# Score matmuls of two heads in separate 64-row halves of TensorE, and a new order within a slot

### What does this kernel compute?

```python
qk = jnp.einsum('bhqd,bhkd->bhqk', q, k)
qk = qk / jnp.float32(np.sqrt(s))
p = jax.nn.softmax(qk, axis=-1)
mask = jnp.triu(jnp.ones((s, s), dtype=p.dtype), k=0)
p = p * mask
z = jnp.einsum('bhqk,bhkd->bhqd', p, v)
```

### Which lines change?

Each head of a pair now has its own 64-row half: 48 rows of products and, behind them, two rows for the maximum. k_rows holds pairs instead of single heads and needs no zeros. The matmuls of head 0 read partitions from 0 and those of head 1 partitions from 64. In a slot, both maximum matmuls come first, then the two transposed score matmuls, then the half sum step, then other matmuls. Before, the half sum step stood between the two maximum matmuls (or at the slot's end in one slot of 16), and the transposed scores came after the other matmuls.

```diff
-ROWS_ALL = 2 * ROWS
-ROWS_M = ROWS_ALL + 4
+ROWS_M = ROWS + 2
+TILE = 64
...
-        k_rows = [sb(f"k_rows{n}", [P, H, S], BF16) for n in range(2)]
+        k_rows = [sb(f"k_rows{n}", [P, PAIRS, S], BF16) for n in range(2)]
...
                 for hp in range(2):
-                    h = 2 * pair + hp
-                    last = nc.tensor.matmul(scoresT[s % 2][:, hp, :], k_rows[b.buf][0:ROWS_M, h, kt * P:(kt + 1) * P],
-                                            q_rows[b.buf][0:ROWS_M, pair, :], start=True, stop=True)
+                    r = TILE * hp
+                    last = nc.tensor.matmul(scoresT[s % 2][:, hp, :],
+                                            k_rows[b.buf][r:r + ROWS_M, pair, kt * P:(kt + 1) * P],
+                                            q_rows[b.buf][r:r + ROWS_M, pair, :], start=True, stop=True)
                 last.then_inc(sm["scoresT_ready"], 1)
...
-                nc.tensor.matmul(max_bank(b, u, hp), q_rows[b.buf][0:ROWS_ALL, pair, qt * P:(qt + 1) * P],
-                                 k_rows[b.buf][0:ROWS_ALL, 2 * pair + hp, :], start=True, stop=True
+                r = TILE * hp
+                nc.tensor.matmul(max_bank(b, u, hp), q_rows[b.buf][r:r + ROWS, pair, qt * P:(qt + 1) * P],
+                                 k_rows[b.buf][r:r + ROWS, pair, :], start=True, stop=True
                                  ).then_inc(sm["scores_ready"], 1)
...
                 for s in range(UNITS):
                     if units_of_max(i, s):
-                        max_unit(*units_of_max(i, s), 0)
-
-                    late = s % 16 == LAG
-                    if step_of(i, s) and not late:
+                        for hp in range(2):
+                            max_unit(*units_of_max(i, s), hp)
+                    if has(i, "attend"):
+                        score_unit(i, s)
+                    if step_of(i, s):
                         sum_step(*step_of(i, s))
-                    if units_of_max(i, s):
-                        max_unit(*units_of_max(i, s), 1)
...
-                    if has(i, "attend"):
-                        score_unit(i, s)
-                    if step_of(i, s) and late:
-                        sum_step(*step_of(i, s))
```

More of the change, by code:

```diff
@@ L132, in build @@
         exponents = sb("exponents", [P, 3, T])
-        one_rows = sb("one_rows", [4, 2, S], BF16)
+        one_rows = sb("one_rows", [2, PAIRS, S], BF16)
         w_nat = sb("w_nat", [P, 3, D])
@@ L196, in build @@
         o_sb = sb("o_sb", [P, T, D])
-        names = """weights_in ff_in consts_set ident_set ident_made ones_made one_rows_set one_rows_made one_rows_in
-            k_zeroed values_zeroed w_transposed w_copied bv_done abs_done abs_summed thr_done neg_done
+        names = """weights_in ff_in consts_set ident_set ident_made ones_made one_rows_made one_rows_in
+            values_zeroed w_transposed w_copied bv_done abs_done abs_summed thr_done neg_done
             tern_done diff_done ternary_done ffT_done ffT_copied""".split()
@@ L278, in _ @@
             for n in range(2):
-                for pair in range(PAIRS):
-                    sp.dma_start(k_rows[n][ROWS_ALL:ROWS_M, 2 * pair:2 * pair + 2, :], one_rows[:, :, :]
+                for hp in range(2):
+                    sp.dma_start(k_rows[n][TILE * hp + ROWS:TILE * hp + ROWS_M, :, :], one_rows[:, :, :]
                                  ).then_inc(sm["one_rows_in"], DMA)
@@ L290, in shift_out @@
                 for hp in range(2):
-                    r = ROWS_ALL + 2 * hp
+                    r = TILE * hp + ROWS
                     sp.dma_start(q_rows[b.buf][r:r + 2, 4 * g:4 * g + 4, :],
@@ L334, in body @@
                     wait(sp, sm["scoresT_ready"], i, UNITS, UNITS, setup)
-                    if prep.reg is None and prep.offset < 2:
-                        sp.wait_ge(sm["k_zeroed"], prep.offset + 1)
                     for which, rows in ((0, q_rows), (1, k_rows)):
                         for hp in range(2):
[L339 to L342, removed]
+                            sp.dma_start(rows[prep.buf][TILE * hp:TILE * hp + ROWS, :, :],
                                          part_dram[which].rearrange("(r hp) k q -> hp k r q", hp=2)[hp]
@@ L385, in score_unit @@
                     pe.wait_ge(sm["ffT_copied"], 1)
-                    pe.wait_ge(sm["one_rows_in"], DMA * 2 * PAIRS)
+                    pe.wait_ge(sm["one_rows_in"], DMA * 4)
                     wait(pe, sm["max_done"], b, 2 * UNITS, 2 * LEAD)
@@ L679, in _ @@
         def _(dve):
-            def setup_rows():
-                for n in range(2):
-                    nc.vector.memset(k_rows[n][0:ROWS_ALL, :, :].bitcast(F32), 0.0).then_inc(sm["k_zeroed"], 1)
             def setup_ff():
@@ L867, in body @@
                                                     ).then_inc(sm["xs_done"], 1)
-                            if prep.reg is None and prep.offset == 0:
-                                setup_rows()
                         if s == 29:
@@ L887, in _ @@
             nc.gpsimd.memset(ones[:, :], 1.0).then_inc(sm["ones_made"], 1)
-            nc.gpsimd.memset(one_rows[:, :, :], 1.0).then_inc(sm["one_rows_set"], 1)
+            nc.gpsimd.memset(one_rows[:, :, :], 1.0).then_inc(sm["one_rows_made"], 1)
             pool.wait_ge(sm["ident_set"], 2)
@@ L892, in _ @@
                                         pattern=[[-1, P]], channel_multiplier=1).then_inc(sm["ident_made"], 1)
[L894 to L899, removed]
             pool.wait_ge(sm["consts_set"], 1)
```

### What did one profiled run look like?

One profiled execution on the slowest core, in us unless ns is written; L12 is line 12 of the kernel. 1 busy time (PEld: TensorE's weight loads), 2 busy tenths in 40 slices (PEclk: granted clock), 3 DMA queues, 4 the chain that ended last, 5 costly groups with the idle time before them and its releaser, 6 DMA issues.

```text
span 1223.3 us, 28679 instructions
## 1 busy us (share of the span) xinstructions
PE 1094.7 (89%) x8941; PEld 443.6 (36%) x8941; DVE 904.8 (74%) x2010; ACT 846.9 (69%) x1234; POOL 699.0 (57%) x1275
## 2 busy tenths in 40 slices
PE   2589999999999799979999699996999999999824
PEld 0223334344343334324343343433343443433222
DVE  5787987878888587857888488885878788785131
ACT  2127677877777677766778577775787877777832
POOL 5223364757567385745848275672857575645542
PEclk9869999999999899989999899998999999999966
DMA  3341414041232314040141402323140412200000
GB/s 111 69 105 46 103 39 97 24 107 40 77 75 63 82 35 106 24 124 25 44 106 29 106 20 79 73 63 72 46 105 20 110 32 73 60 28 3 27 9 9
DMA packets 100795, 75.38 MB, mean 62 GB/s; under 512 B 8544, under 2 KB 100448, under 8 KB 100640
## 3 DMA queue, kind: packets, MB, share of 16 engines
q1 hardware_dynamic: 100640, 73.43, 24.1%
HBM read 39.19 MB, written 34.08 MB: 60 GB/s over the span
## 4 chain that ended last, share of the span: by engine, by line
PE 81%; DVE 8%; issue 4%; ACT 4%; POOL 3%; DMA 0%; SPq 0%; ACTq 0%; POOLq 0%; DVEq 0%
PE scores L408 21%; PE scoresT L393 16%; PE sums L425 14%; PE sums L435 7%; PE sums L429 6%; PE misc L485 5%; PE misc L517 4%; DVE neg_max L800 4%; PE misc L475 2%; PE misc L493 1%; PE misc L441 1%; PE misc L527 1%; PE misc L500 1%; PE misc L531 1%; ACT hT L621 1%
## 5 line engine op out<-in xcount | busy, mean ns | idle before, releaser
L800 DVE TENSOR_REDUCE neg_max<-scores 128x1 f32<-128x512 f32 x1000 | 667.9, 686 | 205.2 <-PE scores L408 201.1
L672 ACT ACTIVATE probs<-scoresT 128x1024 f32<-128x1024 f32 x512 | 514.2, 1021 | 164.4 <-PE scoresT L393 163.1
L922 POOL TENSOR_SCALAR_AFFINE_SELECT diag<-probs 128x256 f32<-128x256 f32 x512 | 210.8, 413 | 351.8 <-ACT probs L672 336.9
L408 PE MATMUL scores<-k_rows,q_rows 96*128 96x512 bf16 x1000 | 386.7, 390 | 25.3 <-DVE neg_max L800 11.7
L393 PE MATMUL scoresT<-q_rows,k_rows 100*128 100x512 bf16 x1024 | 308.1, 382 | 2.1 <-ACT probs L672 2.1
L425 PE MATMUL sums<-probs,one_only 128*32 128x512 f32 (+3 forms) x2048 | 192.9, 449 | 26.5 <-issue 23.0
L408 PEld LDWEIGHTS scores<-k_rows,q_rows 96*128 96x128 bf16 x1000 | 96.3, 96 | 323.6 <-DVE neg_max L800 143.4
L393 PEld LDWEIGHTS scoresT<-q_rows,k_rows 100*128 100x128 bf16 x1024 | 96.2, 100 | 109.1 <-issue 56.1
L435 PE MATMUL sums<-probs,v_one 128*32 128x128 f32 (+2 forms) x1536 | 119.6, 383 | 0.0
L429 PE MATMUL sums<-diag,v_only 128*32 128x128 f32 x2048 | 107.6, 282 | 0.0
L425 PEld LDWEIGHTS sums<-probs,one_only 128*32 128x32 f32 x2048 | 41.0, 108 | 129.8 <-issue 90.2
(11 more groups left out here) (144 smaller groups left out, 1181.0 us busy)
## 6 DMA issues: line engine op xcount, KB each, us to landing
part_dram<-parts SPq DMA_DIRECT2D x192, 128.0 KB, 2.3
q_rows<-part_dram SPq DMA_DIRECT2D x32, 384.0 KB, 5.3
k_rows<-part_dram SPq DMA_DIRECT2D x32, 384.0 KB, 8.0
x_in<-in_L_attn_embedded_dram SPq DMA_DIRECT2D x16, 256.0 KB, 2.8
xn_dram<-xn SPq DMA_DIRECT2D x16, 256.0 KB, 2.2
x_res<-in_L_attn_embedded_dram SPq DMA_DIRECT2D x16, 256.0 KB, 7.8
xn_res<-xn_dram SPq DMA_DIRECT2D x16, 256.0 KB, 8.9
out_dram<-o_sb SPq DMA_DIRECT2D x16, 256.0 KB, 2.4
```

The source lines that it names most:

```text
L408: nc.tensor.matmul(max_bank(b, u, hp), q_rows[b.buf][0:ROWS_ALL, pair, qt * P:(qt + 1) * P], k_rows[b.buf][0:ROWS_ALL, 2 * pair + hp, :], ...
L672: nc.scalar.activation(probs[s % RING][:, :, :], scoresT[s % 2][:, :, :], ACT.Exp, scale=INV_SQRT_S).then_inc(sm["exp_done"], 1)
L800: nc.vector.tensor_reduce(neg_max[:, 2 * (u // T) + hp, u % T:u % T + 1], max_bank(b, u, hp), AX_X, ALU.max, negate=True).then_inc(sm["max ...
L922: nc.gpsimd.affine_select(out=diag[s % RING][:, :, :], in_=probs[s % RING][:, :, kt * P:(kt + 1) * P], compare_op=ALU.is_ge, fill=0.0, bas ...
```

### What were the times without the change?

| what | value |
|---|---|
| time, median of 3 runs (lowest to highest) | 1224.98 us (1220.03 to 1229.39) |
| span of the profiled execution | 1223.3 us |
| PE busy | 1094.7 us (89%), 8941 matmuls |
| PEld busy | 443.6 us (36%) |
| DVE busy | 904.8 us (74%) |
| ACT busy | 846.9 us (69%) |
| POOL busy | 699.0 us (57%) |
| chain that ended last, by engine | PE 81%, DVE 8%, issue 4%, ACT 4%, POOL 3% |
| its largest lines | scores L408 21%, scoresT L393 16%, sums L425 14%, L435 7%, L429 6% |

### What was predicted before the run?

TensorE, busy 71.86 of 72 us a body, was taken to set the pace, VectorE's 59.84 us being the next floor. Of at most 195 us, about 105 us would come off, giving 1120 us (1050 to 1195).

### Did it help?

Change in run time: +3.0%.

The changed kernel took 1266.95 us (median; 1260.56 to 1270.75), the kernel before in the same comparison 1227.18 us (1220.03 to 1231.09). The ratio is 1.0301 with a 95% interval of 1.0265 to 1.0338: about 3% slower. I had forecast 1120 us.

The account below looks back on a forecast made before the run.

Parts of the forecast that it names:

- the two row halves work at the same time: Two heads' score matmuls in different row halves were expected to overlap, a transposed pair taking 0.39 us instead of 0.60.
- 0.60 us of TensorE's time a slot, 307 us in all: Saving if TensorE alone counted: 0.21 us from paired transposed scores plus 0.39 us from paired maxima, in 512 slots.
- A gain of 105 us: Whole kernel: the gain counted on, a little over half of 195 us, after waits and uneven slots.
- the 195 us: Whole kernel: the most that could come off, 12.2 us a body, down to 1030 us.
- VectorE's own busy time would set the pace: In each body, VectorE's 59.84 us busy was taken as the next floor after TensorE.
- 71.86 us busy of 72: TensorE's busy time in the profiled body, from which the forecast took it to set the pace.
- the second maximum would hold up the scores until its bank is reduced: In a slot, the second maximum matmul delays the transposed scores; one reason not all of 195 us comes off.
- The way to the other side that I named, 1275 us: Halves take turns and the second maximum's wait costs TensorE 0.1 us in each of 512 slots; slower by over 1%: 0.12.
- the setup off the steady path adds nothing: Zero fills and setup transfers, outside the steady path, were claimed to add nothing to the gain.

### Why was the prediction wrong?

**The main cause.** The kernel became 3% slower (1266.95 us against 1227.18 us) because the transposed score matmuls moved ahead of the other matmuls of their slot, and in slot 1 that puts them in front of the 16 down projections of the feed-forward stage. TensorE did its matmuls in program order. In that slot ScalarE is behind with a Gelu and a table load, so the scores find no free bank: TensorE started nothing for 3.17 us in the body shown, the down projections, whose input was ready, started 3.8 us after the Gelu's end instead of 0.79 us, and the granted clock fell soon after the idle time (0.57 against 1.00), so they took 3.38 us instead of 1.95 us. With the scores put back behind the other matmuls in this one slot of 32 and all else as changed, the kernel took 1219.78 us: 47 us came back, more than the whole loss.

**That the two row halves work at the same time: right.** I inferred it from the column strips of the sum step, whose matmuls overlap. (I counted eight strips; the kernel writes four, with two matmuls in each.) Two transposed scores of a pair take 0.39 us together, where they took 0.60 us. The Trainium skill, "TensorEngine Tiling (Array Packing)", Key Properties, says that different tiles can load weights and multiply in parallel, and the trace agrees with these numbers.

**0.60 us of TensorE's time a slot, 307 us in all, if both pairs of a slot (transposed scores and maxima) run together: about half of it came.** The busy times of the two groups of score matmuls, added up, fell by 174 us (694.8 to 520.5 us); counted once where the groups overlap, they fell by 158 us (580.2 to 422.2 us). Counted by start times in the trace, 331 of 512 pairs of transposed scores started together and 253 of 500 pairs of maxima. In most other pairs of maxima the second matmul waited for its own bank (at 724.52 and 725.12 us in one slot, with 0.21 us idle before the second), and two matmuls that wait for different things do not start together; the first of the scores behind it then ran beside the second maximum, the second score started 0.14 us later, and the pair took 0.52 us instead of 0.39. With both maxima in a row and the scores late, 508 of the 512 pairs of scores started together (and 236 of the 500 pairs of maxima). Yet in that fastest kernel the two groups are busy for 419.4 us, hardly less than the 422.2 us here: pairs that came apart are not what made the changed kernel slow.

**A gain of 105 us, "a little over half" of the 195 us that I allowed until VectorE's own busy time would set the pace: too much even for the better order.** With the halves alone the kernel took 1217.77 us (ratio 0.9896), with the halves and the maxima in a row but late scores 1191.59 us (0.9707), 38 us less than before. In that best case TensorE was busy for 85 us less than before (1009.7 us), but its idle time grew from 128.6 to 177.2 us. By medians over the bodies, nine of the 32 intervals between exponentials, 16.1 of 66.2 us in the kernel before, are the same within 0.06 us in all the kernels; the longest, 5.56 us, spans the Gelu and its table loads. There TensorE does not set the pace, however full its row looks: 71.86 us busy of 72 did not mean that each of its microseconds was worth one of the end. Nor is that stretch like all others: in the 72 us on either side of it TensorE was busy for 63.32 and 62.55 us. In four bodies of the kernel before, the two intervals around a body's first exponential take 11.1 to 13.3 us together, against 1.9 us in most others, and TensorE stands still for most of that; in the fastest kernel they take 13.3 to 15.8 us. A shorter score matmul gains nothing in such places. These readings rest on the traces and were not tried apart.

**The step that failed.** The prediction held the new order's waits to be a discount on a gain, nearly half of the 195 us, and looked for them at VectorE: the second maximum would hold up the scores until its bank is reduced. It put at nothing the wait of the scores themselves for ScalarE, and the ready matmuls that they now hold up. The maxima in a row were a gain (26 us on top of the halves alone); the scores' wait for ScalarE was the loss. With both maxima in a row, early scores cost about 75 us (1191.59 to 1266.95 us); with the half sum step between the maxima they cost 39 us (1217.77 to 1257.13 us). The size of the gain was misjudged too, but the sign was lost here.

**The way to the other side that I named, 1275 us, had the time and not the reason.** It needed halves that take turns and 0.1 us more of TensorE's wait for VectorE in each slot. The halves ran together. The weight loads of the maximum scores did wait longer for VectorE, 281.3 us against 143.4 us, 0.27 us a slot; but with the scores put back in one slot of 32 they still waited 272.7 us, and the kernel was 47 us faster. So those 47 us were not in that wait; they were in that one slot.

**That the setup off the steady path adds nothing: borne out in size.** The first exponential of the probabilities started at 77.9 us instead of 81.9 us, a gain of 4 us, small beside the 49 us that the 16 bodies lost in the profiled execution.

**What stays open.** With slot 1 repaired the kernel is still about 28 us slower than with all scores late. With the scores late in slots 1 to 9 it took 1216.71 us, so at most a few microseconds of the 28 are in these slots. Of the 1.72 us a body that are then left, 1.14 us lie, by the traces, between a body's eleventh exponential and its last: there five of the 21 intervals are 0.4 to 0.6 us longer each, and two are 0.65 and 0.73 us shorter. TensorE's weight loads wait 253.1 us for VectorE there and 164.3 us with all scores late; whether that is the cause, no run tells.

### What carries over to other kernels?

Before an instruction is moved forward in an engine's program, ask what it waits for in every slot, the worst one above all, and what ready work then stands behind it: an engine that works in order, as TensorE did here, turns a wait that other work used to cover into idle time. A matmul that waits for a slow consumer belongs behind the matmuls that are ready, and a pair meant to run together needs both of its waits to end before it. When an engine looks full, work out interval by interval which engine sets the pace before its saved time is counted as time won.

### What did the runs show of the hardware that I had not expected?

Idle time on TensorE cost twice. After 2.88 us without a matmul, the scores, the half sum step and then the down projections followed, and the granted clock was 0.57 over the 3.6 us of the latter (full speed is 2.4 GHz, the lower level 1.2 GHz), and 16 down projections took 3.38 us; with the clock at 1.00 the same 16 took 2.05 us, in a kernel that differs only in the place of the scores in that slot. Such an idle time did not always bring the lower clock: of the ten bodies with one, the clock was 0.50 to 0.74 over the 16 down projections in nine (2.69 to 3.78 us) and 1.00 in one (2.05 us). Over the whole kernel these matmuls were busy for 82.1 us in the changed kernel and 69.7 us with the one slot repaired, so about 12 of the 47 us can be theirs.

Two matmuls in separate row halves took the time of one (0.39 us) when they were released together; released one after the other by VectorE, at 724.52 and 725.12 us in one slot, they took 0.39 us each, 0.60 us apart, and TensorE idled between them.
